# TensorE sums the products of two units in one visit at six places of a chunk, and the loads of W wait for a transposition

### What is the reference?

```python
e = jnp.stack([tbl_f[ids[:, f]] for f in range(32)], axis=1)      # 2048 x 32 x 64
row, col = np.triu_indices(32, k=1)                               # 496 pairs
z = jnp.einsum('bni,oni,bno->bn', e[:, row], kernel, e[:, col])
h = jnp.concatenate([z, dense_ctx], axis=1)                       # 2048 x 512
h = jnp.maximum(h @ W_top1 + b_top1, 0.0)
h = jnp.maximum(h @ W_top2 + b_top2, 0.0)
y = h @ W_top3
```

### What was edited?

Units 2 and 3, 6 and 7, 10 and 11, 14 and 15, 18 and 19, 22 and 23 of each chunk are summed together, at the place where the second of the two was summed before. None of these places holds a transposition of a four. The other twelve units keep visits of their own. The loads of W in the last chunk also wait until its seventh four is transposed.

```diff
-BATCHES = [range(u, u + 1) for u in range(UNITS)]
+TWO_UNITS = (2, 6, 10, 14, 18, 22)
+BATCHES = [range(u, u + 1 + (u in TWO_UNITS)) for u in range(UNITS) if u - 1 not in TWO_UNITS]
...
                     if c == CHUNKS - 1 and p == 3:
+                        sp.wait_ge(transposed, c * FOURS + FOURS - 1)
                         sp.wait_ge(t_done, c * N_ITEMS + w_items)
                         sp.dma_start(w1_raw[:], w1.rearrange("(k p) n -> p k n", p=P)).then_inc(w1_loaded, 16)
                         sp.dma_start(w2_raw[:], w2.rearrange("(k p) n -> p k n", p=P)).then_inc(w2_loaded, 16)
```

### Where does the old version spend its time?

The page is one execution under the profiler, slowest core; times in us unless marked ns, Lnnn a source line. Parts: engine busy times, 40 slices in busy tenths (PEclk is TensorE's granted clock), DMA queues, the critical chain, the costliest instruction groups (busy, mean ns, idle before and its releaser), DMA issues.

```text
span 750.6 us, 20814 instructions
## 1 busy us (share of the span) xinstructions
PE 700.4 (93%) x7392; PEld 457.9 (61%) x7392; DVE 647.3 (86%) x600; ACT 580.3 (77%) x3817; POOL 494.3 (66%) x522
## 2 busy tenths in 40 slices
PE   0049999999999999999999999999999999999998
PEld 0036666666666666666666666666666665667886
DVE  3559999999999999999999999999999999894411
ACT  6859885898769995999589958985898768994642
POOL 6777777777777777777777777777777777330000
DMA  7742222323222132213321322232223225062000
GB/s 226 219 112 63 50 70 55 69 56 70 57 63 63 35 84 70 63 28 69 88 54 41 70 66 60 56 70 56 70 56 70 56 63 144 12 211 62 10 1 0
DMA packets 48800, 53.29 MB, mean 71 GB/s; under 512 B 14964, under 2 KB 35828, under 8 KB 48696
## 3 DMA queue, kind: packets, MB, share of 16 engines
q1 hardware_dynamic: 32312, 35.16, 17.2%
q0 software_dynamic: 16384, 16.81, 10.6%
HBM read 31.07 MB, written 4.20 MB: 47 GB/s over the span
## 4 chain that ended last, share of the span: by engine, by line
PE 65%; POOL 20%; issue 7%; DMA 4%; ACT 2%; DVE 1%; SPq 1%; POOLq 0%; DVEq 0%
PE t_ps L567 28%; PE z_ps L579 17%; POOL landing L507 16%; PE t_ps L557 7%; POOL nat L507 4%; PE x_ps L536 3%; DMA k_raw<-kern 3%; PE t_ps L617 2%; PE t_ps L619 2%; PE t_ps L618 2%; PE t_ps L635 1%; PE t_ps L633 1%; PE t_ps L634 1%; DVE k_lo L779 1%; DMA landing<-tbl,ids_sb 1%
## 5 line engine op out<-in xcount | busy, mean ns | idle before, releaser
L507 POOL DMA_INDIRECT landing<-tbl,ids_sb x384 | 362.9, 945 | 117.0 <-issue 116.1
L692 ACT ACTIVATE product<-product 128x64 f32<-128x64 f32 x1792 | 429.5, 247 | 8.4 <-DVE product L819 8.4
L819 DVE TENSOR_TENSOR product<-t_ps,xt 128x1024 f32<-128x1024 f32 x352 | 417.4, 1217 | 21.1 <-PE t_ps L567 18.4
L692 ACT ACTIVATION_READ_ACCUMULATOR product<-product 128x1 f32 x1792 | 345.6, 193 | 0.0
L567 PE MATMUL t_ps<-x_hi,k_hi 64*128 64x256 f32 x1536 | 240.3, 310 | 10.4 <-DVE k_lo L779 10.4
L567 PEld LDWEIGHTS t_ps<-x_hi,k_hi 64*128 64x128 f32 x1536 | 145.2, 186 | 168.7 <-DVE product L819 98.3
L567 PE MATMUL t_ps<-x_hi,k_lo 64*128 64x256 f32 x1536 | 216.9, 279 | 0.0
L567 PE MATMUL t_ps<-x_lo,k_hi 64*128 64x256 f32 x1536 | 216.5, 279 | 0.0
L579 PE MATMUL z_ps<-product,selector 128*32 128x512 f32 x1536 | 204.4, 604 | 0.0
L507 POOL DMA_INDIRECT nat<-tbl,ids_sb x128 | 121.1, 946 | 40.0 <-issue 37.2
L567 PEld LDWEIGHTS t_ps<-x_hi,k_lo 64*128 64x128 f32 x1536 | 146.2, 187 | 1.7
(11 more groups left out here) (48 smaller groups left out, 458.0 us busy)
## 6 DMA issues: line engine op xcount, KB each, us to landing
xe<-xt SPq DMA_DIRECT2D x128, 64.0 KB
xe<-xt SPq DMA_DIRECT2D x64, 128.0 KB
k_raw<-kern SPq DMA_DIRECT2D x15, 512.0 KB, 4.8
landing<-tbl,ids_sb POOLq DMA_INDIRECT x384
z_raw<-z_scratch SPq DMA_DIRECT2D x4, 1024.0 KB, 7.0
nat<-tbl,ids_sb POOLq DMA_INDIRECT x128, 2.4
z_scratch<-z_stage SPq DMA_DIRECT2D x8, 256.0 KB
z_scratch<-z_stage SPq DMA_DIRECT2D x32, 32.0 KB
```

The lines of the kernel that those rows point to most:

```text
L507: pool.indirect_dma_start(out=to[:, t, a, :], out_offset=None, in_=tables[f][:, :], in_offset=bass.IndirectOffsetOnAxis(ap=ids_sb[:, c * T ...
L692: last = act.activation(place, place, ACT.Copy, accum_out=z_nat[:, c % 2, t, row:row + 1])
L819: dve.tensor_tensor(out, t, x, op=ALU.mult).then_inc(products_done, 1)
```

### What were the times without the change?

| | |
|---|---|
| time, median of 3 | 751.35 us |
| profiled execution | 752.42 us, span 750.6 us, granted clock 1.0 |
| TensorE (PE) busy | 700.4 us, 93% |
| VectorE (DVE) busy | 647.3 us, 86% |
| ScalarE (ACT) busy | 580.3 us, 77% |
| GpSimd (POOL) busy | 494.3 us, 66% |
| chain that ended last | PE 65%, POOL 20%, issue 7%, DMA 4% |

### What was expected?

The prediction took GpSimd's gathers, 80 us for a chunk's 64, to bound the middle of the kernel. W's wait 3.3 us plus pairs 0.5 us gave 3.8 us, 751.35 to 747.5 us, range 745.3 to 749.3 us.

### Faster or slower?

The kernel now needs 1.5% more time.

The kernel takes 763.09 us (median of 4 runs, 762.45 to 763.71) against 751.49 us for the kernel before on the same chip: a ratio of 1.0153, 95% interval 1.0139 to 1.0166. That is 11.6 us more where 3.8 us less was forecast. The profiled execution has a span of 761.5 us (before 750.6) at the same granted clock of 1.0.

What follows compares the result with a forecast made beforehand.

Steps and rivals of the forecast that it cites:

- the pairs of all chunks before the last: Gathers bind there, so savings go back into waiting; only last-chunk pairs at units 10, 14, 18 count, about 0.5 us.
- A pair saves 0.15 us and perhaps as much again: TensorE's sums: two units together take 1.85 us, one takes 1.00 us; 48 pairs give 7 us of TensorE.
- The closeness of the two engines: Pair phase: TensorE busy without a gap and VectorE for 77.38 of 80 us, side by side near their limits.
- the strongest way to the other side: Late W crowds the eighth four and its rounding, double visits starve VectorE's three slots: 753 us; chance of slower 0.05.
- Whatever it saves there it gives back waiting for a four to land: Middle of the kernel: 64 gathers for a chunk take 80 us, unchanged, so TensorE cannot pull ahead by much.
- The wait for W: Last chunk: with W's load behind it, the seventh four lands sooner and its transposition moves by some 3.3 us.
- the use of the eighth four near 651 us: Last chunk: W's traffic meets the eighth four, which even with 6.75 us lands at 648.4 us, ahead of its use.

### Why was the prediction wrong?

**The main cause.** Two of the six pairs, units 6+7 and 10+11, took a visit away from a place where TensorE runs up to VectorE: the second item behind it needs a four's low part and a free slot from VectorE. With these two pairs alone the kernel took 761.05 us against 751.46 us, 9.6 of the 11.6 us; with the pairs moved one unit sooner (5+6 and 9+10), so that the double visit stands ahead of those items, it took 749.82 us. (All of these include the wait ahead of W's loads, which alone gave 750.85 us.) At the first costly place TensorE arrives about 1.1 us sooner, stands 0.6 us until VectorE has caught up, and then sums for 1.86 us while VectorE works off what the three slots hold and stands 0.5 us. The place leaves the chunk 0.54 us longer, and the second one adds some 0.86 us. The forecast had put the pairs of all chunks before the last at nothing; the pairs cost 1.4 us in each of chunks 1 to 6.

**The step that failed: a pair was priced by its own duration.** "A pair saves 0.15 us and perhaps as much again" treats the place of a visit as free. As a figure of TensorE's work it was about right: by estimate, adding up the usual distances between the starts of its instructions gives 78.5 us for a chunk before and 76.8 us after, some 0.28 us less for each pair. But what a chunk lasts beyond that work, TensorE's waits, went from 0.2 to 3.3 us. With 6+7 and 10+11 paired and units 6 and 10 then not summed at all, so with some 2.2 us less to do, a chunk became only 0.25 us shorter. A visit there was filler: TensorE would have waited for most of that time anyway.

**The closeness of the two engines was read right and not used.** The forecast said that both run near their limits, TensorE without a gap and VectorE for 77.38 of 80 us, and that VectorE holds only three slots. With two engines so close, what a change of order costs depends on where it makes each wait. That was put down as the strongest way to the other side, but as a remark, at 753 us and 5%, without asking where in a chunk each double visit would stand and what the item behind it waits for.

**"Whatever it saves there it gives back waiting for a four to land" held.** With the pairs at units 5 and 9, chunks took 78.4 us until TensorE came up to the gathers; then it stood 1.24 us and a chunk took 79.7 us. In the changed kernel itself this did not bind, since its chunks of 80.1 us are as long as the gathers' 80 us.

**The wait for W, forecast at 3.3 us, was mis-sized.** TensorE had stood 1.87 us ahead of the last chunk's seventh four, transposed at 638.41 us; the forecast had it come there 1.4 us sooner still, at 635 us. With the wait ahead of W's loads alone it came at 636.40 us and did not stand. The kernel took 750.85 against 751.46 us, ratio 0.9994 (0.9984 to 1.0004), so nothing that can be told from zero. In the changed kernel TensorE came to this four only at 648.24 us, 17 us after its last gather had gone out (631.21 us), and did not stand there either. What W's wait was worth beside the six pairs, no run shows. The forecast also put the use of the eighth four near 651 us by a row that is a visit to the sums; in the kernel before it was transposed at 654.23 us, which changes nothing in the sum.

**How far a busy share could have warned.** TensorE was the busiest engine of this kernel, with 80.00 us in 80. The Trainium skill, page "Perfetto Trace Analysis", section "Identifying the Most-Contended Engine", advises to optimize the engine with the highest occupancy first, and warns that matmul busy time is no good measure of how close TensorE is to its roofline. The advice alone did not carry here: TensorE was the busiest (93% in the profile before), the change cut the busy time of its sums by 9.8 us, and the kernel became 11.6 us slower. On the warning, no run here measures the distance to the roofline. More slots might loosen the coupling, which was not tried, but `t_ps` takes 12 KB of a partition, `x_ps` and `z_ps` 2 KB each. The Trainium skill, page "PSUM — Partial Sum Buffer", section "PSUM: the matmul accumulator", gives 8 banks of 2 KiB, so by it there is no room for a fourth slot; no run here shows it.

**What stays open.** With the other four pairs alone the kernel took 752.68 us, 1.2 us more than before and 1.8 us more than with W's wait alone. In chunk 0, which took 79.6 us for 78.0, 0.85 us of it has the same pattern: TensorE stands 0.75 us for a slot behind the place where the visit for unit 14 had been, then makes the double visit, and VectorE stands 0.43 us. No run moved that pair, so there the cause is read from the trace and not tested. The 0.1 us of each other chunk was not followed.

### What carries over to other kernels?

When two engines hand tiles to each other over a few slots and both are over 95% busy, don't price a moved piece of work by its duration: look at what the first engine would have waited for in the place that the piece leaves, and at how many slots the second has left while the longer piece runs. Put the longer piece ahead of the item with the wait, not behind it; here that alone was worth 11.2 us, at two places of a chunk. Ahead of merging, list for each place the item behind it and its latest wait.

### What did the runs show of the hardware that was not expected?

The busy time of TensorE hides short waits. Those in the changed kernel added up to some 3.3 us a chunk by the starts of the matmuls, an estimate, while its row for 80 us shows only 80.00 - 78.45 = 1.55 us of idle time. A matmul's end is modelled 0.28 us behind its start where the next starts 0.12 us behind it, so a wait below some 0.16 us does not show as idle. The starts of instructions show it. The end being modelled, this is a property of the profile's rows, and not of the engine.
